# Projections by halves of the heads, the rest between head 0's maximum products, and another order of products in cross-attention

## The edit

The rotary items of queries and keys alternate, half 0 of the heads first. Head 0's operands are loaded once the eight items of half 0 are stored; twelve rotary items stand ahead of head 0's maxima, and the other four, the values, the context keys and the context values stand one by one behind the items of the prologue on TensorE. ScalarE issues the stores of the parts, and half of head 0's loads, in place of SyncE; GpSimd takes the low parts of the context keys. The stream and the rotary tables arrive in four pieces each, on two queues. The slopes' row is stored from 128 columns repeated, and a few small tiles go or move. In cross-attention the key operands of three heads are loaded when the mask row is placed, ahead of the query items, and head 0's queries once half of those are stored. A string, `beat`, sets the order within a cross-attention block (S a score, f a fill, P the values of the block before), and `lay_out` assigns fills and scores to the two row groups of TensorE by turns.

```diff
+    def lay_out(self):
+        group, left, self.orders = {}, [self.nm // 2, self.nm // 2], []
+        for b in range(self.nb):
+            slot = (b + LEAD) % self.nb
+            fills = list(range(self.first(slot), self.first(slot + 1)))
+            blocks, order, last = [[0, 1], [2, 3]], [], None
+            for op in self.beat:
+                if op == "P":
+                    last = None
+                    continue
+                if op == "f" and not fills:
+                    continue
+                room = left if op == "f" else [len(q) for q in blocks]
+                g = 1 - last if last is not None else int(room[1] > room[0])
+                if not room[g]:
+                    g = 1 - g
+                if op == "f":
+                    group[fills.pop(0)] = g
+                    left[g] -= 1
+                else:
+                    order.append(blocks[g].pop(0))
+                last = g
+            assert not fills
+            self.orders.append(tuple(order))
+        self.table, count = [], [0, 0]
+        for n in range(self.nm):
+            g = group[n]
+            self.table.append((count[g] // self.split + TT // 2 * g, count[g] % self.split))
+            count[g] += 1
...
-        return n // 8 + TT // 2 * (n // 2 % 2), n // 4 % 2 * 2 + n % 2
+        return self.table[n]
...
-CROSS = Plan(NXP // P, XCH, False, 4, 4)
+CROSS = Plan(NXP // P, XCH, False, 4, 4, "SfSffSfPSf")
...
-        PREP1 = items_of("q", QB) + items_of("k", QB) + items_of("xk", NXP // 4)
+        PREP1 = [(kind, half, c * QB, QB) for half in range(CT) for c in range(4) for kind in "qk"]
+        KEYS = items_of("xk", NXP // 4)
         PREP2 = items_of("xq", QB)
+        FIRST = len(PREP1) - 4
         dest = {"q": qD, "k": kD, "xk": kxD, "xq": qxD}
-        NPREP = len(PREP1)
+        NPREP = len(PREP1) + len(KEYS)
+        def prep_banks(i):
+            return (B[0], B[1]) if i % 2 == 0 else (B[2], B[7])
+        def single_bank(n):
+            return (B[0], B[1], B[2], B[7])[n % 4]
...
+        def load_head(engine, A, plan, qsrc, ksrc, h, c, groups=(0, 1), which="qk"):
+            QF32, KF32 = QO.bitcast(F32), KO.bitcast(F32)
+            head = bass.ds(h * D, D)
+            ld = A.loaded[c]
+            for g in groups:
+                q = QF32[64 * g + BIAS_ROWS:64 * g + M_ROWS, c, :]
+                k = KF32[64 * g + BIAS_ROWS:64 * g + M_ROWS, c, 0:plan.nk * P]
+                cols = slice(g * HALF, (g + 1) * HALF)
+                if "q" in which:
+                    engine.dma_start(q[0:2 * D, :], qsrc[0:2, head, cols]).then_inc(ld, 16)
+                    engine.dma_start(q[2 * D:3 * D, :], qsrc[0, head, cols]).then_inc(ld, 16)
+                if "k" not in which:
+                    continue
+                engine.dma_start(k[0:2 * D, :], ksrc[0:1, head, :].to_broadcast([2, D, plan.nk * P])).then_inc(ld, 16)
+                engine.dma_start(k[2 * D:3 * D, :], ksrc[1, head, :]).then_inc(ld, 16)
+                if A is SA:
+                    engine.dma_start(KF32[64 * g + 1:64 * g + BIAS_ROWS:2, c, :],
+                                     slD[bass.ds(h * 6, 6), :][0:4:2, :]).then_inc(ld, 16)
+        def first_head_ready(engine):
+            stored(engine, 8)
+            engine.wait_ge(s_slout, 16)
+            engine.wait_ge(s_const, 16 * 2 * RING)
...
-            sp.dma_start(XT[:, :, :], xT.rearrange("(k p) n -> p k n", p=P)).then_inc(s_x, 16)
             sp.dma_start(wqkv[:, :, :], wqkvT.rearrange("(k p) n -> p k n", p=P)).then_inc(s_w, 16)
-            sp.dma_start(wrot[:, :, :], wrotT.rearrange("(k p) n -> p k n", p=P)).then_inc(s_w, 16)
-            sp.dma_start(cosS, cosT).then_inc(s_rope, 16)
-            sp.dma_start(sinS, sinT).then_inc(s_rope, 16)
+            for c in range(4):
+                cols = slice(c * QB, (c + 1) * QB)
+                sp.dma_start(XT[:, :, cols], xT.rearrange("(k p) n -> p k n", p=P)[:, :, cols]).then_inc(s_x[c], 16)
             sp.dma_start(CX[:, :, 0:NX], ctxT.rearrange("(k p) n -> p k n", p=P)).then_inc(s_c, 16)
...
+                    first_head_ready(sp)
+                    load_head(sp, A, plan, qsrc, ksrc, 0, 0, (0,))
+                    sp.wait_ge(s_q, 16)
+                    sp.dma_start(X[:, :, :], x.rearrange("(t p) c -> p t c", p=P)).then_inc(s_m, 16)
+                    stored(sp, 16)
                     sp.wait_ge(s_neg, 16)
-                    sp.wait_ge(s_const, 16 * 2 * RING)
-                for h in range(RING):
-                    load(h, h)
-                if alibi:
-                    store_parts(PREP1[16:], 16)
+                    for h in range(1, RING):
+                        load_head(sp, A, plan, qsrc, ksrc, h, h)
+                else:
+                    for h in range(RING):
+                        load_head(sp, A, plan, qsrc, ksrc, h, h, (0, 1), "k")
+                    stored(sp, NPREP + len(PREP2) // 2)
+                    load_head(sp, A, plan, qsrc, ksrc, 0, 0, (0, 1), "q")
+                    stored(sp, NPREP + len(PREP2))
+                    for h in range(1, RING):
+                        load_head(sp, A, plan, qsrc, ksrc, h, h, (0, 1), "q")
...
-            store_parts(PREP2, NPREP)
-            stored(NPREP + len(PREP2))
             attention_loads(XA, CROSS, qxD, kxD)
...
-                    pool.wait_ge(s_slout, 16)
-                    pool.wait_ge(s_q, 16)
                     for piece in range(8):
                         table(0, 0, piece)
                     pool.wait_ge(s_vs, TT)
-                    stage(0, 0)
-                    pool.wait_ge(s_vs, TT + NXP // P)
-                    for i in range(3):
-                        pool.wait_ge(s_st[i], 16 * (NPREP // 3))
-                    for h in range(1, RING):
+                    for h in range(RING):
                         stage(h, h)
-                        for piece in range(8):
-                            table(h, h, piece)
+                    for j in range(len(KEYS)):
+                        i, w = len(PREP1) + j, KEYS[j][3]
+                        pool.wait_ge(s_kc, j + 1)
+                        pool.wait_ge(s_kh, j + 1)
+                        pool.tensor_tensor(parts[:, i % 3, 1, 0:w], QF[:, i % 3, 0:w], parts[:, i % 3, 0, 0:w].bitcast(F32),
+                                           ALU.subtract).then_inc(s_kl, 1)
+                    for piece in range(8):
+                        table(1, 1, piece)
                     pool.wait_ge(s_m, 16 * 5)
                     pool.tensor_tensor(X[:, :, :], X[:, :, :], bpS[:, :].unsqueeze(1).to_broadcast([P, TT, C]), ALU.add).then_inc(s_xb, 1)
+                    stored(pool, NPREP)
+                    for piece in range(8):
+                        table(2, 2, piece)
                     pool.wait_ge(A.table, 8 * RING)
                     pool.wait_ge(s_xb, 1)
+                    pool.wait_ge(s_vs, TT + NXP // P)
...
+            def beside_maxima(n):
+                if n < 4:
+                    prep_item(PREP1[FIRST + n], FIRST + n)
+                    return
+                n -= 4
+                bank = single_bank(n)
+                if n < TT:
+                    if n < 4:
+                        pe.wait_ge(s_prepfree, len(PREP1) - 1 + n // 2)
+                    else:
+                        pe.wait_ge(s_vs, n - 3)
+                    v_proj(XT, wqkv, 2 * C, n, bank)
+                elif n < TT + len(KEYS):
+                    j = n - TT
+                    if j == 0:
+                        pe.wait_ge(s_c, 16 * 6)
+                        pe.wait_ge(s_zero, 3)
+                    if j < 4:
+                        pe.wait_ge(s_vs, n - 3)
+                    else:
+                        pe.wait_ge(s_kh, j - 3)
+                    kind, half, c0, w = KEYS[j]
                     for k in range(CT):
-                        mm = pe.matmul(B[4 + i % 2][:, 0:C], src[:, k, t * P:(t + 1) * P], wt[:, k, off:off + C],
+                        mm = pe.matmul(bank[:, 0:w], xwk[:, k, half * P:(half + 1) * P], CX[:, k, c0:c0 + w],
                                        start=(k == 0), stop=(k == CT - 1))
-                    mm.then_inc(s_v, 1)
-            pe.wait_ge(s_x, 16)
+                    mm.then_inc(s_xk, 1)
+                elif n < TT + len(KEYS) + NXP // P:
+                    t = n - TT - len(KEYS)
+                    if t < 4:
+                        pe.wait_ge(s_kh, len(KEYS) - 3 + t)
+                    else:
+                        pe.wait_ge(s_vs, TT + t - 3)
+                    v_proj(CX, xwv, 0, t, bank)
             pe.wait_ge(s_w, 32)
-            prep(PREP1[0:16], 0)
-            v_proj(XT, wqkv, 2 * C, TT, 0)
-            pe.wait_ge(s_c, 16 * 6)
-            pe.wait_ge(s_zero, 3)
-            prep(PREP1[16:], 16)
-            v_proj(CX, xwv, 0, NXP // P, TT)
+            for i in range(FIRST):
+                prep_item(PREP1[i], i)
...
+                        if plan.beat:
```

(146 more changed lines are left out.)

155 lines of the change are left out of this document (68 added, 87 removed).

## The computation

```python
q, k, v = split(x @ qkv_w.T)
q, k = q * cos + rotate_half(q) * sin, k * cos + rotate_half(k) * sin
s = q @ k.T * D**-0.5 + minimum(pos_k - pos_q, 0) * slope[h] * 8
x = layernorm(x + softmax(s) @ v @ proj_w.T + proj_b)
q, k, v = x @ Wq.T, ctx @ Wk.T, ctx @ Wv.T
s = where(mask, q @ k.T / D**0.5, -inf)
x = layernorm(x + softmax(s) @ v @ Wo.T)
x = layernorm(x + sum of the two best of 8 experts: gelu(x @ w1.T + b1) @ w2.T + b2, by softmax of the two router logits)
```

## The kernel as it stood

| | us |
|---|---|
| median of three runs | 2141.86 (2141.07 to 2147.95) |
| the profiled execution, its own time | 2133.19 |
| its span in the profile | 2131.4 |
| TensorE busy in the span | 1883.6 (88%) |
| VectorE busy | 1406.8 (66%) |
| ScalarE busy | 1152.7 (54%) |
| GpSimd busy | 361.4 (17%) |
| chain that ended last, TensorE's share | 71% |
| chain that ended last, VectorE's share | 13% |

### Profiler output for the unedited kernel

How to read it: one execution, slowest core, us unless ns; L and a number is a source line. 1 busy time by engine, 2 the same in 40 slices (tenths; PEclk the granted TensorE clock), 3 DMA queues, 4 the chain that set the end, 5 groups by cost and what they waited for, 6 DMA issues and landing times.

```text
span 2131.4 us, 28733 instructions
## 1 busy us (share of the span) xinstructions
PE 1883.6 (88%) x10052; PEld 971.4 (46%) x10052; DVE 1406.8 (66%) x2859; ACT 1152.7 (54%) x2244; POOL 361.4 (17%) x566
## 2 busy tenths in 40 slices
PE   6908899999999999986799999999999859999994
PEld 2504333333333333333444333333432447888883
DVE  6507899999999999515788989898893261000003
ACT  1200477777777777752067777777776512222221
POOL 6104022222222222010000000000000002333331
PEclk9956799999999999978579999999997958999997
DMA  6420001000010000002100010100000034666664
GB/s 234 160 101 16 2 25 36 33 28 26 25 37 34 26 26 25 2 1 90 48 11 30 22 39 21 37 24 32 29 21 1 11 119 125 196 190 174 180 188 113
DMA packets 76809, 135.39 MB, mean 64 GB/s; under 512 B 11204, under 2 KB 55389, under 8 KB 74445
## 3 DMA queue, kind: packets, MB, share of 16 engines
q1 hardware_dynamic: 67610, 121.36, 16.9%
q0 software_dynamic: 9056, 12.21, 3.1%
HBM read 103.77 MB, written 29.11 MB: 62 GB/s over the span
## 4 chain that ended last, share of the span: by engine, by line
PE 71%; DVE 13%; ACT 6%; issue 4%; DMA 3%; SPq 2%; POOL 0%; POOLq 0%; DVEq 0%; ACTq 0%
PE banks L856 20%; PE banks L846 17%; PE banks L808 11%; PE banks L1030 8%; PE banks L1042 7%; ACT XT L1095 4%; DVE wset L1256 3%; DVE skip L1256 2%; PE banks L760 2%; ACT late L1095 2%; DVE CM L1252 2%; DVE CM L1250 1%; PE banks L923 1%; PE banks L764 1%; PE banks L819 1%
## 5 line engine op out<-in xcount | busy, mean ns | idle before, releaser
L1095 ACT ACTIVATE XT<-banks 128x512 f32<-128x512 f32 x1240 | 665.8, 601 | 346.2 <-PE banks L846 256.5
L808 PE MATMUL banks<-oper 52*128 52x512 f32 (+1 forms) x2048 | 719.9, 445 | 49.1 <-DMA oper<-kxD 26.2
L846 PE MATMUL banks<-oper 54*128 54x512 f32 x1856 | 696.5, 461 | 48.5 <-ACT XT L1095 20.1
L1250 DVE TENSOR_REDUCE CM<-banks 128x1 f32<-128x402 f32 x1024 | 515.0, 568 | 78.6 <-PE banks L808 71.4
L808 PEld LDWEIGHTS banks<-oper 52*128 52x128 f32 x2048 | 357.0, 196 | 315.7 <-DVE CM L1250 175.0
L846 PEld LDWEIGHTS banks<-oper 54*128 54x128 f32 x1856 | 308.9, 189 | 404.9 <-ACT XT L1095 239.6
L1095 ACT ACTIVATE late<-banks 128x512 f32<-128x512 f32 x616 | 334.3, 601 | 108.1 <-PE banks L846 93.6
L856 PE MATMUL banks<-XT,VS 128*32 128x512 f32 x2480 | 342.2, 625 | 2.0 <-ACT XT L1095 1.4
L1460 DVE TENSOR_SCALAR YS<-banks,gs 128x256 f32<-128x256 f32 x46 | 22.3, 484 | 310.7 <-PE banks L1042 256.4
L1162 ACT ACTIVATE HID<-banks,b1E 128x256 f32<-128x256 f32 x184 | 77.0, 470 | 224.9 <-PE banks L1030 224.9
L856 PE MATMUL banks<-late,VS 128*32 128x512 f32 x1232 | 168.4, 619 | 0.3
(11 more groups left out here) (190 smaller groups left out, 1473.6 us busy)
## 6 DMA issues: line engine op xcount, KB each, us to landing
W<-in_w1T_dram SPq DMA_DIRECT2D x23, 1024.0 KB
W<-in_w2T_dram SPq DMA_DIRECT2D x23, 1024.0 KB, 5.5
oper<-kD SPq DMA_DIRECT2D x32, 256.0 KB
oper<-kxD SPq DMA_DIRECT2D x32, 208.0 KB
qD<-parts SPq DMA_DIRECT2D x8, 512.0 KB, 2.7
kD<-parts SPq DMA_DIRECT2D x8, 512.0 KB, 2.7
oper<-qD SPq DMA_DIRECT2D x32, 128.0 KB
oper<-kD SPq DMA_DIRECT2D x32, 128.0 KB
```

Of the source, the lines that this page charges most:

```text
L808: mm = pe.matmul(slot[:, n * QB:n * QB + ch], QO[64 * g:64 * g + M_ROWS, c2, col:col + P], KO[64 * g:64 * g + M_ROWS, c2, k0:k0 + ch], sta ...
L846: pe.matmul(bank, KO[64 * g:64 * g + S_ROWS, c, b * P:(b + 1) * P], QO[64 * g:64 * g + S_ROWS, c, q0:q0 + QB], start=True, stop=True).then ...
L1095: act.activation(PT[(c * plan.nu + u) % PRING], S[(c * plan.nu + u) % SBANKS], ACT.Exp).then_inc(A.exps, 1)
L1250: dve.tensor_reduce(CM[:, a, b:b + 1], slot[:, 0:ch], AX.X, ALU.max).then_inc(A.freed, 1)
```

## Forecast, written ahead of the run

The prediction saw three serial bounds: the start, the operand wait before cross-attention, and busy TensorE and VectorE inside it. Gains of 79, 20 and 20 us sum to 119: 2142 - 119 = 2023 us, range 1992 to 2060.

## Measured

The kernel now needs 4.6% less time.

The changed kernel takes 2045.59 us (median of three runs, 2043.11 to 2046.70), against 2141.86 before: a ratio of 0.9541, 95% interval 0.9510 to 0.9571, 96 us less.

The account below looks back on a forecast made before the run.

Parts of the forecast that it names:

- the start: From kernel start to first scores: they come at 150 us instead of 229.03, a gain of 79 us.
- the beginning of cross-attention: Before cross-attention's first maximum product: only head 0's queries remain behind the stores; 26.16 us wait becomes about 6, gaining 20.
- Within cross-attention: Order within a cross-attention block: the third score waits less for ScalarE's exponentials, a gain of 20 us.
- The load: At the start: maxima wait only for twelve rotary items, some 48 us, and head 0's load; first maximum near 64 us.
- The overlap: At the start: 53 us of TensorE work beside 57.2 us of maxima; first scores at 121 if all hides, 174 if none.
- the step behind the number: In cross-attention blocks: the fourth score no longer stands right before the next block's three, so the third waits less; 20 us.
- The way to a slower time: In cross-attention: neighbouring maximum products fill four ring slots, stalling TensorE 0.6 us in 208 blocks, 125 us; time about 2168.
- The cap that VectorE sets: Within cross-attention: VectorE, busy 54.01 of 60 us, caps the gain at 10% of 583 us, thus 58.

## Afterwards

### Why the prediction held in sum and missed in its parts

The forecast was 2023 us in a range of 1992 to 2060, as a sum of 79 us at the start, 20 at the beginning of cross-attention and 20 within it. Measured were 2046 us, and in the profiles 36.6, 15.7 and 27.9. That the time still lies in the range is in part luck: the miss of 42 us at the start would by itself have put it at 2065. What made up for it are 8 us more within cross-attention than forecast, some 11 us in stretches that the change leaves alone, and 6 us by which the medians lie further apart than the two profiled executions.

**The main cause of the 96 us** is idle time of TensorE taken out at two places, and fewer neighbouring products on one row group at a third. At the start TensorE had stood 50.2 us ahead of the context keys; their stores now go out on another queue, the work runs beside head 0's maxima, and the first scores come 36.6 us earlier: up to them TensorE was idle 82.3 us before and 41.7 after, and busy 146.7 and 150.7. Which of the edits at the start gave how much of this was not run. Before cross-attention the wait for operands fell from 26.2 to 10.5 us; with the loads of the first three heads, keys and queries, put back behind all the query stores it was 25.9 us again and the kernel took 2063.7 us. Within cross-attention a head takes 35.76 instead of 37.24 us, 22 us over the 15 heads that also make maxima; the other 6 of the 27.9 are left for the first and last head, where the granted clock differed.

**The start was the term that was mis-sized: 79 us forecast, 36.6 measured.** The first scores were put at 150 us and came at 192.4. Two steps failed, the load and the overlap.

The load: the first maximum was put near 64 us, as if head 0's load took next to nothing behind the twelfth item. It came at 79.3: TensorE waited 17.7 us for a load whose DMA share stood at 0.12 to 0.14, two engines of sixteen. With the same bytes loaded by 16 rows the wait was 7.7 us. The Trainium skill, page DMA: Bandwidth & Descriptors, section Rules for kernel authors, says that a slowest dimension of fewer than 16, such as a leading broadcast of c copies, confines a transfer to at most c engines; these loads have a slowest dimension of 2, and the trace agrees with its 0.12.

The overlap: the prologue from there to the first scores was put at 86 us, with part of 53 us of added work hidden beside the 57.2 us that head 0's maxima had taken. It took 113.1, more than the 110 that the forecast gave for no overlap at all. But the maxima are TensorE's products too, and it had been busy with them, at a granted clock of 0.50; a window of the kernel before (length, busy us and count of TensorE, weight loads, VectorE, ScalarE and GpSimd, then granted clock, DMA share and GB/s):

```profile
180.00:220.00 40.00, 32.94 (x58) 14.10 (x58) 34.19 (x54) 0.00 (x0) 13.32 (x7) 0.50 0.01 2
```

Over the whole 57.2 us it was busy 47.0, so only some 10 us were free for 53 us of work, and in the changed kernel it was busy 104.9 of the 113.1 us. The sum had no term for the clock: the 57.2 us came from rows at 0.52 in the mean, the 53 us from rows mostly at 1.00. At 1.00 a maximum item and a value item took 1.72 us together in the changed kernel, with VectorE's 1.23 us reduction beneath. Then ScalarE waited 17.5 us in four pieces for stores of the context keys, beside the loads of the next heads; TensorE stood 5.3 us behind it, the clock fell to 0.50 in the course of these waits, and the last nine pairs took about 3.15 us each instead of 1.72, some 13 us. Loads by 16 rows removed the store waits but brought VectorE's small subtraction under GpSimd's 8.8 us addition. With that addition in pieces too, the prologue took 103.2 us in the profiled execution, eight pairs of it still at 3.15 us and a clock of 0.50, and the kernel a median of 2023.3 us, a ratio of 0.9507 to the kernel before that the noise doesn't separate from the change's 0.9541. At 1.72 us those pairs would take 11 us less, which leaves an estimate of 92, not far from the 86 forecast.

How much of the 36.6 us is the new order itself? The kernel before, with nothing changed but the loads by 16 rows, had its first scores at 202.4 instead of 229.0 us, and took 2101.3 us beside 2127.4 of the kernel before. With the change and the loads by 16 rows the first scores came at 183.5. So the shape of the loads alone gives 26.6 us at the start, and on top of it the change gives 18.9, about half of what it gave without.

**The beginning of cross-attention: 20 forecast, 15.7 measured.** The mechanism was right. The remaining wait was 10.5 us instead of 6, since head 0's query loads too have a slowest dimension of 2; with loads by 16 rows the wait was 5.7 us and this stretch 4.7 us shorter.

**Within cross-attention: 20 forecast, 22 measured at the steady pace; the step behind the number is not what decides.** The forecast said that the fourth score stood too near the next block's first three, so that the third waited for ScalarE. As idle time of TensorE that wait did go: 12.9 us in 360 before, none in the changed kernel. But with the old order of kinds put back under the new assignment to row groups it was 19.4 us in 360, and a head took 35.36 us, less than with the new order (35.76). Over eleven heads TensorE was busy 386.3 us before, 379.8 in the changed kernel and 363.4 in that one, and idle 23.4, 13.5 and 25.5. What goes with the pace is how many neighbours share a row group: 38 a head before, 18 after, 14 in that kernel, for 37.24, 35.76 and 35.36 us. With the order of kinds the same, 24 neighbours fewer gave 1.88 us, an estimate of 0.08 us for each; by it the changed kernel's 18 would give 35.67. The forecast had no term for the row groups, so its nearness to 22 us is luck in part. How much the vanished wait is worth by itself stays open, as the new order under the old row groups was not run. The Trainium skill, page TensorE: Matmul & The Clock Gate, section Part 3: Packing small matmuls — row/col tiling, says that products on different row groups of the array run concurrently, and weight loads overlap a running product only there; the trace agrees on the products, with starts within 0.01 us of each other.

**The way to a slower time**, that two neighbouring maximum products fill the ring and stall TensorE 0.6 us in each block, did not come: the list of waits between 1060 and 1420 us has 2.3 us of TensorE's weight loads behind a maximum, in ten waits. The cap that VectorE sets was read rightly: 56.25 of 60 us leave some 6%.

Left open is why the clock stays low at the end of the prologue. In the profiles of all eight kernels it stood at 0.50 for the last 20 us before the first scores. In the changed kernel the products there are the same two kinds as some 40 us earlier, when it was 1.00, and only waits lie between.

### What to carry to other kernels

Moving work beside other work gains only what the transfers around it let through: look at the DMA share during each wait, and where it stands at a small multiple of a sixteenth, change the shape of the load before its place. Where small products alternate between row groups, count neighbours on the same group before reasoning about who waits for whom. Before work is put beside other work, look how busy the engine that does both already is: TensorE had 10 of 57 us free here. And give a prologue a term for the clock: behind waits of a few us, nine pairs of products cost some 13 us more here.

### What the runs showed of the hardware

- TensorE can be busy in the records for 10.00 of 10 us and stay at a granted clock of 0.50: from 170 to 190 us in the changed kernel, behind waits of 0.8, 2.5 and 2.1 us, and from 150 to 170 us, behind a wait of 2.2 us, in the kernel with the loads by 16 rows and the bias in pieces, with pairs of products that ran at 1.00 before the waits.
- A VectorE subtraction of 128x16 with both inputs in SBUF took 8.73 us while GpSimd added 128x4096, and 0.65 us when GpSimd worked in pieces of 256 columns. The Trainium skill, page SBUF — State Buffer, section SBUF: two separate sides, says that a VectorE operation with two SBUF inputs and a GpSimd operation that reads SBUF take an exclusive lock for a whole instruction; the trace agrees, with ends 0.04 us apart. Reductions from PSUM were not held up: 1.22 to 1.23 us each while GpSimd's addition ran in the changed kernel.
- Loads that run on two engines' worth can hold up stores on another queue: stores of the context keys made ScalarE wait 6.6, 3.2, 3.3 and 4.4 us beside the loads of the next heads, and not at all when these loads were issued by 16 rows.
